# The end of two attentions in a one-core, four-layer kernel: batch 0's join moved into the last head group

## The chip, the cores and the metric

One Trainium2 chip, and one of its cores. The kernel is a single launch that keeps all activations in on-chip memory. The metric is device time in microseconds (us) for one execution; a figure for the kernel is the median of several executions. Engines are called by their short names of the profile: PE (TensorE, matrix products; its two clock levels are 1.2 and 2.4 GHz), PEld (its weight loads), DVE (VectorE), ACT (ScalarE), POOL (GpSimd) and SP (SyncE, which issues most transfers).

## What is computed

The input `x` has 2 batches of 512 positions with 128 features. Four layers follow one another: layer 0 (attention and MLP under adaptive norms), layer 1 (an additive attention), layer 2 (attention and MLP again) and layer 3 (attention with wider heads). The change touches layers 0 and 2, which have 16 heads of 8 values each:

```python
def _attention(x, Wqkv, Wproj, bproj):           # layer 0, causal
    scores = jnp.einsum('bhqd,bhkd->bhqk', q, k) * scale
    scores = jnp.where(causal, scores, -jnp.inf)
    attn = jax.nn.softmax(scores, axis=-1)
    out = jnp.einsum('bhqk,bhkd->bhqd', attn, v)
    return out @ Wproj + bproj
xm = _layernorm(x, g1, be1) * (1.0 + sc_a) + sh_a
x = x + gt_a * _attention(xm, Wqkv, Wproj, bproj)
xm = _layernorm(x, g2, be2) * (1.0 + sc_m) + sh_m
h = jax.nn.gelu(xm @ W1 + b1, approximate=False)
x = x + gt_m * (h @ W2 + b2)
```

Layer 2 has the same form without the causal mask. Everything is float32 at the interface.

## The kernel before

Activations lie transposed: 128 features on the partitions, 512 positions along a row, one tile per batch (`xT`, `xm`, `xc`, `sq`, `rs`). The program is written out by hand for each engine, instruction by instruction; an engine executes its list in that order, and semaphores make it wait for others. Nothing reorders work across engines, so the order in the source is the order of each queue.

**Attention of layers 0 and 2** (`Attention8`, used as `att0` and `att2`). Sixteen heads in two batches are done as 8 groups of 4 heads; groups 0 to 3 are batch 0, groups 4 to 7 are batch 1. For each group PE computes a first set of scores only for their row maxima (`pe_max`, L784 and, causal, L787); DVE reduces each of them (`dve_max`, L963). These first scores go through three PSUM banks in turn, so the matmul number m waits until the maximum number m-3 was taken. `pe_turn` (L795, L797) turns the maxima, ACT copies them (`act_turn`, L991), then `pe_scores` (L813) computes the transposed scores in 6 slots (causal) or 8, ACT takes the exponential of each slot (`act_exp`, L1001), POOL masks the causal diagonal blocks (`pool_mask`, L1040), and `pe_values` (L830) multiplies by the values. ACT copies a group's output to `att_out` (`act_output`, L1006). In steady state (`pe_group`) PE works on the scores of group i, the values of group i-1 and the maxima of group i+1 (the first ones of group i+2) side by side. The last group (`pe_last`) has no maxima left to interleave.

**The join** (`Join8`) finishes the attention for each batch b. `pick` (L1105) gathers denominators and numerators of the batch's four groups in two banks, 4 small matmuls each; ACT turns the denominators into inverses (L1126, L1128); DVE multiplies (`xc`, L1139); `project` (L1111) applies the output weights; DVE adds the gated result to the stream (`xT`, L1143), for which POOL has prepared `xb` (L1132).

**The norm and the MLP** (`LayerNorm`, `Mlp`) follow: `centre` (PE, L495), `square` (ACT, L509), `variance` (PE, L499), `rstd` (ACT, L514 and L517), `apply` (DVE, `xc` L533 and `xm` L536), then four `up` matmuls per batch (L560), Gelu (ACT, L589, after a table load), four `down` matmuls per batch (L565), and DVE's update of the stream (L604). A float32 matmul with 512 columns shows as two rows of the trace (x2), a set of four as x8.

Before the change `pe_last` runs only `pick` of batch 0. `Join8.pe` then runs, in this order: project 0, pick 1, centre 0, project 1, variance 0, centre 1, up(0,0), variance 1, the seven other ups, the downs. `pe_last` ends with a wait for the copy of the last group's output (`out_free`), so that all of `Join8.pe` stands behind that copy. In DVE's list `vectors_dve` (L417 to L424, 18 small instructions that make scales, biases and gates for all layers) stands between layer 0's last maximum and the join. In layer 2 the preparation of layer 3's first weights (`act3_weights`, L1531; `dve3_weights`, L1597) stands between the attention and the join of batch 1 on ACT, and before the join on DVE.

## Time and profile before

| | us |
|---|---|
| Median of 3 executions | 563.72 (562.62 to 564.27) |
| The profiled execution's own time | 560.78 |
| its span, first to last instruction | 559.1 |
| its mean granted PE clock | 0.979 of 2.4 GHz |

| Stretch of the profiled execution | us from the span's start |
|---|---|
| Last head group of layer 0, first scores to end of values | 93.85 to 103.05 |
| Project 0 to the start of batch 1's ups, layer 0 | 103.71 to 117.47 |
| Last head group of layer 2, first scores to end of values | 275.14 to 287.51 |
| Project 0 to the start of batch 1's ups, layer 2 | 289.93 to 305.31 |

The profile comes from one execution. Its page gives each engine's busy time, the costliest groups of instructions and the chain of waits: the work that ended last, followed back from the last instruction through what released each step. The trace behind it can be listed in order of time for each engine, with the idle time ahead of an instruction and the engine that ended it in square brackets. A matmul in a stream overlaps the end of the one ahead, so its row is longer than the time it adds; the chain of waits shows the time added.

### The profile page before, as it was taken

To read this page: it belongs to the slowest core of one execution; us is meant where nothing else is said; L and a number is where in the kernel's file an instruction comes from. 1 tells how busy PE (TensorE), PEld (TensorE's weight loads), DVE (VectorE), ACT (ScalarE), POOL (GpSimd) and SP (SyncE) were. 2 spreads that over 40 slices of the span, in tenths; PEclk is the share of its full clock that TensorE was granted. 3 is DMA by queue.
4 is the path that set the end of the run, shared out by engine and by line. 5 is a ranking of instruction groups with operands and counts; after the bars stand their busy time and mean duration, and the time that the engine had idled before them with its cause. 6 is when DMAs were issued, how large, how long until landed. Compare 5 with 4: busy or idle time off the path is not lost.

```text
span 559.1 us, 8091 instructions
## 1 busy us (share of the span) xinstructions
PE 509.1 (91%) x3155; PEld 179.2 (32%) x3156; DVE 349.8 (63%) x570; ACT 330.7 (59%) x438; POOL 180.8 (32%) x184
## 2 busy tenths in 40 slices
PE   6979999899897769999988869999999999999997
PEld 4534443243342312222213333333333333332233
DVE  6887776228434998999512286777777777772121
ACT  2446667564215356888956565766666667655153
POOL 6034444320000000000202217665666655666120
PEclk9999999999999958999989999999999999999999
DMA  5358000000000321000000000000000000000001
GB/s 190 102 150 254 19 13 2 0 1 0 0 0 0 84 87 39 14 18 25 1 15 1 0 15 0 15 2 15 14 2 15 2 14 2 1 1 0 1 0 38
DMA packets 20823, 16.08 MB, mean 29 GB/s; under 512 B 2305, under 2 KB 19890, under 8 KB 20786
## 3 DMA queue, kind: packets, MB, share of 16 engines
q1 hardware_dynamic: 19298, 13.87, 8.7%
q10 hardware_dynamic: 1488, 1.70, 0.9%
q8 instruction: 25, 0.41, 0.3%
q14 instruction: 12, 0.10, 0.1%
HBM read 10.85 MB, written 4.72 MB: 28 GB/s over the span
## 4 chain that ended last, share of the span: by engine, by line
PE 70%; DVE 15%; ACT 5%; issue 2%; POOL 0%; another core or an unknown queue 0%; DVEq 0%; ACTq 0%
PE ps L1471 11%; DVE neg_max L963 9%; PE ps L1452 8%; PE ps L830 7%; PE ps L784 5%; PE ps L1380 4%; PE ps L565 4%; PE ps L1421 4%; PE ps L813 3%; PE ps L1521 3%; PE ps L560 3%; PE ps L1207 2%; PE ps L1460 2%; PE ps L1192 2%; PE ps L1399 2%
## 5 line engine op out<-in xcount | busy, mean ns | idle before, releaser
L963 DVE TENSOR_REDUCE neg_max<-ps 128x1 bf16<-128x512 f32 (+3 forms) x256 | 133.8, 585 | 19.7 <-PE ps L787 12.4
L1001 ACT ACTIVATE big<-ps 128x1024 f32<-128x1024 f32 (+1 forms) x112 | 103.9, 964 | 33.8 <-PE ps L813 33.3
L1619 DVE TENSOR_REDUCE neg_max<-ps 128x2 bf16<-128x1024 f32 x64 | 78.5, 1229 | 32.3 <-PE ps L1421 32.3
L1551 ACT ACTIVATE big<-ps 128x1024 f32<-128x1024 f32 x64 | 65.4, 1022 | 27.9 <-PE ps L1460 25.9
L1660 POOL TENSOR_TENSOR hid<-hid,big 128x1024 f32<-128x1024 f32 x32 | 75.4, 2355 | 8.3 <-ACT big L1551 6.0
L784 PE MATMUL ps<-k_pad,q_st 64*128 64x512 f16 (+4 forms) x256 | 59.7, 364 | 13.7 <-DVE neg_max L963 11.7
L1471 PE MATMUL ps<-big,w_ada 128*64 128x512 f32 x256 | 69.0, 617 | 1.0 <-DVE big L1630 1.0
L1660 POOL TENSOR_TENSOR hid<-big 128x1024 f32<-128x1024 f32 x16 | 42.0, 2628 | 68.5 <-ACT big L1551 68.5
L830 PE MATMUL ps<-big,v_pad 128*32 128x256 f32 (+3 forms) x656 | 61.3, 456 | 0.5
L1051 POOL COPY v_pad<-v_all 128x128 f32<-128x128 f32 x16 | 4.6, 294 | 160.4 <-PE ps L830 85.7
L813 PE MATMUL ps<-q_exp,k_pad 64*128 64x512 f16 (+3 forms) x256 | 40.8, 361 | 2.3 <-ACT q_exp L991 1.0
L1040 POOL TENSOR_SCALAR_AFFINE_SELECT big<-big 128x256 f32<-128x256 f32 x64 | 25.4, 409 | 49.3 <-ACT big L1001 48.4
L784 PEld LDWEIGHTS ps<-k_pad,q_st 128*128 128x128 f16 (+1 forms) x256 | 19.1, 96 | 68.9 <-DVE neg_max L963 53.0
L1564 ACT ACTIVATE hid<-ps 128x512 f32<-128x512 f32 x16 | 9.6, 598 | 36.9 <-PE ps L1485 36.9
L597 POOL TENSOR_SCALAR xb<-xT,gate_b 128x512 f32<-128x512 f32 x6 | 9.4, 1566 | 59.1 <-DVE xm L536 59.1
L560 PE MATMUL ps<-xm,w_up 128*128 128x512 f32 x48 | 22.6, 603 | 3.8 <-DVE xm L536 3.8
L533 DVE TENSOR_TENSOR xc<-ps,rs 128x512 f32<-128x512 f32 x14 | 9.7, 690 | 25.7 <-ACT rs L517 25.7
L787 PE MATMUL ps<-mask_q,ident 128*128 128x128 f16 x128 | 25.4, 222 | 0.0
L1460 PE MATMUL ps<-k_pad,k_mx 64*128 64x512 f16 x128 | 24.3, 376 | 0.7 <-DVE k_lo L1604 0.7
L604 DVE SCALAR_TENSOR_TENSOR xT<-ps,mods,xb 128x512 f32<-128x512 f32 x6 | 4.5, 750 | 30.7 <-PE ps L565 30.7
L830 PEld LDWEIGHTS ps<-big,v_pad 128*32 128x32 f32 x656 | 14.1, 109 | 28.3 <-ACT big L1001 13.4
L1380 PE MATMUL ps<-k_pad,w_ada 128*128 128x512 f16 x60 | 22.5, 378 | 0.1
(226 smaller groups left out, 804.9 us busy)
## 6 DMA issues: line engine op xcount, KB each, us to landing
k_pad<-stacked SPq DMA_DIRECT2D x56, 32.0 KB, 1.8
w_pair<-in_L_cond_W_qkv SPq DMA_DIRECT2D x8, 192.0 KB, 2.7
stacked<-hid SPq DMA_DIRECT2D x8, 128.0 KB, 2.3
stacked<-q_hi SPq DMA_DIRECT2D x8, 128.0 KB, 2.3
stacked<-k_hi SPq DMA_DIRECT2D x8, 128.0 KB, 2.3
q_st<-stacked SPq DMA_DIRECT2D x2, 384.0 KB, 3.4
w_up<-in_L_cond_W SPq DMA_DIRECT2D x3, 256.0 KB, 4.1
w_down<-in_L_cond_W SPq DMA_DIRECT2D x3, 256.0 KB, 5.0
```

The source lines that it names most:

```text
L560: nc.tensor.matmul(ps[:, 4 * b + m, :], w_up[:, self.layer, m * P:(m + 1) * P], xm[:, b, :], start=True, stop=True).then_inc(self.up_ps, 1)
L784: last = nc.tensor.matmul(dst, q_st[rows, i, t * P:(t + 1) * P], k_pad[rows, i % 3, j, 0:self.seen[t]], start=True, stop=not self.causal)
L813: last = nc.tensor.matmul(ps[:, bank + h, off:off + self.width[k]], k_pad[rows, i % 3, self.k_tile(e + 2 * h), k * P:(k + 1) * P], q_exp[r ...
L830: last = nc.tensor.matmul(ps[VW * j:VW * (j + 1), 7, T - self.width[k] + part * n:T - self.width[k] + (part + 1) * n], v_pad[:, i % 2, k, ...
L963: nc.vector.tensor_reduce(neg_max[:, i % 2, t, at:at + 1], ps[:, self.max_bank(self.together * m + h), 0:self.seen[t]], AX_X, ALU.max, neg ...
L1001: nc.scalar.activation(probs[:, i % 2, e:GH:2, at:at + n], ps[:, bank:bank + 2, 0:n], ACT.Exp, scale=self.scale).then_inc(self.exp_done.se ...
L1380: last = nc.tensor.matmul(ps[:, bank, :], w[:, i, :], x[:, u % NB, :], start=(n == 0), stop=(n == 2))
L1452: nc.tensor.matmul(ps[:, score_bank(k) + h, :], kk[s][rows, keys], qq[s][rows, :], start=(m == 0), stop=False)
L1471: last = nc.tensor.matmul(ps[DW * h:DW * (h + 1), 2, :], v_pair[:, u % VRING, k, DW * h:DW * (h + 1)], probs3[:, u % 2, h, k, :], start=(k ...
L1551: nc.scalar.activation(probs3[:, u % 2, :, k, :], ps[:, bank:bank + 2, :], ACT.Exp, scale=DW ** -0.5).then_inc(exp3_done, 1)
L1619: nc.vector.tensor_reduce(neg_max3[:, u % 2, t, :, 0], ps[:, bank:bank + 2, :], AX_X, ALU.max, negate=True).then_inc(max3_taken, 1)
L1660: nc.gpsimd.tensor_tensor(out=total, in0=probs3[:, u % 2, :, 0, :] if k == 1 else total, in1=probs3[:, u % 2, :, k, :], op=ALU.add).then_i ...
```

## The change

In both attentions `pe_last` now contains batch 0's whole join up to the variance of the norm behind it: pick 0 moves from behind slot 4 to behind slot 1 and the second value set, and project 0, centre 0 and variance 0 are put between the last slots and value sets. `Join8.pe` now starts with pick 1 and puts the four ups of batch 0 beside batch 1's chain: pick 1, up(0,0), up(0,1), project 1, up(0,2), centre 1, up(0,3), variance 1, the four ups of batch 1, the downs. `project` writes bank 6. ACT gets batch 0's inverses behind the third exponential of the last group, batch 0's square behind the sixth, and its `rstd` ahead of the copy of the last group's output. DVE applies batch 0's norm ahead of batch 1's join (`dve_norm`). POOL makes batch 0's `xb` ahead of the last group. For that, `vectors_dve` moves on DVE from behind the last maximum of layer 0 to behind group 5's. Layer 3's first weights are prepared behind batch 0's four Gelus on ACT, and behind the norms on DVE.

PE, layer 0, from the last slots of the last group to the join's start, before (`den_sel` and `num_sel` are pick, `w_o` is project, `centre_mat` is centre):

```order
L813 MATMUL ps<-q_exp,k_pad 128x256 x2
L813 MATMUL ps<-q_exp,k_pad 128x128 x2
L1105 MATMUL ps<-hid,den_sel 32x512 x4
L1105 MATMUL ps<-hid,num_sel 32x512 x4
L813 MATMUL ps<-q_exp,k_pad 128x256 x2
L813 MATMUL ps<-q_exp,k_pad 128x128 x2
L830 MATMUL ps<-big,v_pad 32x512 x4
L830 MATMUL ps<-big,v_pad 32x384 x4
L830 MATMUL ps<-big,v_pad 32x256 x4
L830 MATMUL ps<-big,v_pad 32x128 x4
L1111 MATMUL ps<-xc,w_o 128x512
L1105 MATMUL ps<-hid,den_sel 32x512 x4
```

and the same place now:

```order
L815 MATMUL ps<-q_exp,k_pad 128x256 x2
L815 MATMUL ps<-q_exp,k_pad 128x128 x2
L1128 MATMUL ps<-xc,w_o 128x512
L815 MATMUL ps<-q_exp,k_pad 128x256 x2
L815 MATMUL ps<-q_exp,k_pad 128x128 x2
L832 MATMUL ps<-big,v_pad 32x512 x4
L495 MATMUL ps<-xT,centre_mat 128x512
L832 MATMUL ps<-big,v_pad 32x384 x4
L499 MATMUL ps<-sq,mean_mat 128x512
L832 MATMUL ps<-big,v_pad 32x256 x4
L832 MATMUL ps<-big,v_pad 32x128 x4
L1120 MATMUL ps<-hid,den_sel 32x512 x4
```

Project, centre and variance of batch 0 now stand among the last group's slots and values, and pick 1 is the first thing behind them.

DVE, layer 0, from group 2's maxima on, before (96 maxima are groups 2 to 7):

```order
L963 TENSOR_REDUCE neg_max<-ps 128x1 x96
L417 CAST counts<-counts_i 64x512
L424 TENSOR_SCALAR gate_b<-mods,cols 128x2
L319 TENSOR_SCALAR ln_g<-mods 128x2
L323 SCALAR_TENSOR_TENSOR ln_b<-ln_g,cols,mods 128x2
```

and now:

```order
L968 TENSOR_REDUCE neg_max<-ps 128x1 x64
L417 CAST counts<-counts_i 64x512
L424 TENSOR_SCALAR gate_b<-mods,cols 128x2
L319 TENSOR_SCALAR ln_g<-mods 128x2
L323 SCALAR_TENSOR_TENSOR ln_b<-ln_g,cols,mods 128x2
```

The 32 maxima of groups 6 and 7 now stand behind the small vector instructions instead of ahead of them.

The core of the diff:

```diff
@@ pe_last
-                self.pe_scores(pe, i, 0)
-                self.pe_values(pe, i - 1, 0)
...
-                self.pe_scores(pe, i, 4)
-                pe.wait_ge(*self.out_free.at(NG))
-                join.pick(pe, 0)
+                for s in range(KT):
+                    self.pe_scores(pe, i, s)
+                    self.pe_values(pe, i - 1, s)
+                    if s == 1:
+                        pe.wait_ge(*self.out_free.at(NG))
+                        join.pick(pe, 0)
+                self.pe_scores(pe, i, 4)
+                join.project(pe, 0)
                 self.pe_scores(pe, i, 5)
                 self.pe_values(pe, i, 0)
+                join.norm.centre(pe, 0, join.stream)
                 for s in range(6, self.slots):
                     self.pe_scores(pe, i, s)
-                for k in range(1, KT):
-                    self.pe_values(pe, i, k)
+                    if s == 6:
+                        self.pe_values(pe, i, 1)
+                if self.slots == 6:
+                    self.pe_values(pe, i, 1)
+                join.norm.variance(pe, 0)
+                self.pe_values(pe, i, 2)
+                self.pe_values(pe, i, 3)
                 pe.wait_ge(*self.out_free.at(NGRP))
@@ Attention8.dve
                 for i in range(2, NGRP):
                     for n in range(self.steps):
                         self.dve_max(dve, i, n)
+                    if late and i == NGRP - 3:
+                        late(dve)
@@ Attention8.act
-                for s in range(4):
-                    self.act_exp(act, NGRP - 1, s)
-                self.act_output(act, NGRP - 2)
-                for s in range(4, self.slots):
+                for s in range(3):
                     self.act_exp(act, NGRP - 1, s)
                 join.act(act, 0)
+                self.act_exp(act, NGRP - 1, 3)
+                self.act_output(act, NGRP - 2)
+                self.act_exp(act, NGRP - 1, 4)
+                self.act_exp(act, NGRP - 1, 5)
+                join.norm.square(act, 0)
+                for s in range(6, self.slots):
+                    self.act_exp(act, NGRP - 1, s)
+                join.norm.rstd(act, 0)
                 self.act_output(act, NGRP - 1)
@@ Attention8.pool
                 for i in range(NGRP):
+                    if i == NGRP - 1:
+                        pool.wait_ge(mods_done, N_MODS_DONE)
+                        join.pool(pool, 0)
@@ Join8.pe
-                self.project(pe, 0)
                 self.pick(pe, 1)
-                mlp.norm.centre(pe, 0, self.stream)
+                mlp.up(pe, 0, 0)
+                mlp.up(pe, 0, 1)
                 self.project(pe, 1)
-                mlp.norm.variance(pe, 0)
-                mlp.norm_up(pe, self.stream)
+                mlp.up(pe, 0, 2)
+                self.norm.centre(pe, 1, self.stream)
+                mlp.up(pe, 0, 3)
+                self.norm.variance(pe, 1)
+                for m in range(MLP):
+                    mlp.up(pe, 1, m)
                 mlp.downs(pe, beside)
@@ DVE's list
-                att0.dve(dve, beside=mods_dve)
-                vectors_dve(dve)
-                join0.dve(dve)
-                norm0b.dve(dve)
+                att0.dve(dve, beside=mods_dve, late=vectors_dve)
+                join0.dve_norm(dve)
...
                 att2.dve(dve)
+                join2.dve_norm(dve)
                 dve3_weights(dve, 0)
-                join2.dve(dve)
-                norm2b.dve(dve)
@@ ACT's list
                 att2.act(act, join2)
-                act3_weights(act, 0)
                 join2.act(act, 1)
-                norm2b.act_skewed(act)
-                mlp2.act(act)
+                norm2b.square(act, 1)
+                norm2b.rstd(act, 1)
+                mlp2.act(act, beside=lambda act: act3_weights(act, 0))
```

## Rows read from the trace of the kernel before

**Rows 1.** The page: busy time of the engines, and the chain of waits by engine.

```profile
PE 509.1 (91%) x3155; PEld 179.2 (32%) x3156; DVE 349.8 (63%) x570; ACT 330.7 (59%) x438; POOL 180.8 (32%) x184
...
PE 70%; DVE 15%; ACT 5%; issue 2%; POOL 0%; another core or an unknown queue 0%; DVEq 0%; ACTq 0%
```

**Rows 2.** Chain of waits, layer 0's end: start us, us added, engine and line.

```profile
95.77 0.78 PE ps L830 x8
...
96.82 0.57 PE ps L830 x8
...
97.66 0.35 PE ps L830 x8
...
98.28 1.85 PE ps L1105 x16
...
103.71 1.13 PE ps L1111 x2
104.84 1.04 PE ps L1105 x8
...
117.47 3.70 PE ps L560 x8
```

**Rows 3.** ACT in order of time, layer 0's end: start us, us, instruction.

```profile
100.45 0.81 ACT L1001 ACTIVATE big<-ps 128x768 f32<-128x768 f32 x1 [0.75 <-PE ps L813]
101.16 0.59 ACT L1126 ACTIVATE rs<-ps 128x512 f32<-128x512 f32 x1
101.78 0.63 ACT L1128 ACTIVATE rs<-rs 128x512 f32<-128x512 f32 x1
...
110.03 0.69 ACT L514 ACTIVATE rs<-ps,eps 128x512 f32<-128x512 f32 x1 [1.65 <-PE ps L499]
```

**Rows 4.** DVE in order of time, layer 0's join and norm.

```profile
102.54 0.69 DVE L1139 TENSOR_TENSOR xc<-ps,rs 128x512 f32<-128x512 f32 x1 [7.30 <-ACT rs L1128]
104.88 0.75 DVE L1143 SCALAR_TENSOR_TENSOR xT<-ps,mods,xb 128x512 f32<-128x512 f32 x1 [1.65 <-PE ps L1111]
...
112.14 0.55 DVE L536 TENSOR_SCALAR xm<-xc,ln_g,ln_b 128x512 f32<-128x512 f32 x1
```

**Rows 5.** PE in order of time, layer 0: up(0,0), which stands ahead of variance 1.

```profile
112.74 1.12 PE L560 MATMUL ps<-xm,w_up 128*128 128x512 f32 x2 [1.64 <-DVE xm L536]
```

**Rows 6.** DVE in order of time: maxima around group 5's last, and the small instructions' ends.

```profile
76.67 2.64 DVE L963 TENSOR_REDUCE neg_max<-ps 128x1 bf16<-128x512 f32 x6 [0.61 <-PE ps L787]
...
91.15 1.16 DVE L963 TENSOR_REDUCE neg_max<-ps 128x1 bf16<-128x384 f32 x2 [0.59 <-PE ps L787]
...
95.02 0.22 DVE L424 TENSOR_SCALAR gate_b<-mods,cols 128x2 f32<-128x2 f32 x1
```

**Rows 7.** PE in order of time: its wait for group 5's last maximum.

```profile
75.06 0.34 PE L784 MATMUL ps<-k_pad,q_st 128*128 128x384 f16 x1 [0.16 <-DVE neg_max L963]
```

**Rows 8.** PE in order of time, layer 2's end: last values, project 0, batch 1's ups.

```profile
284.56 2.95 PE L830 MATMUL ps<-big,v_pad 128*32 128x512 f32 x24
289.93 2.01 PE L1111 MATMUL ps<-xc,w_o 128*128 128x512 f32 x2 [2.41 <-DVE xc L1139]
...
305.31 3.70 PE L560 MATMUL ps<-xm,w_up 128*128 128x512 f32 x8 [0.17 <-DVE xm L536]
```

**Rows 9.** ACT in order of time, layer 2's end: the last two exponentials.

```profile
284.46 1.94 ACT L1001 ACTIVATE big<-ps 128x1024 f32<-128x1024 f32 x2 [0.29 <-PE ps L813]
```

**Rows 10.** DVE in order of time, layer 2's end: layer 3's weights ahead of the join.

```profile
288.62 0.56 DVE L1597 SCALAR_TENSOR_TENSOR w_lo<-w_pair,w_ada 128x384 f16<-128x384 f32 x1 [15.13 <-ACT w_ada L1531]
```

**Rows 11.** Stretches: us, busy PE, PEld, DVE, ACT, POOL (instructions); PEclk, DMA share, GB/s.

```profile
103.70:117.50 13.80, 11.72 (x37) 3.83 (x37) 4.67 (x7) 6.30 (x10) 3.06 (x2) 1.00 0.00 0
288.20:305.30 17.10, 13.29 (x36) 4.07 (x36) 5.83 (x9) 6.66 (x11) 1.57 (x1) 0.90 0.05 13
```

**Rows 12.** Stretches, PE alone: us, PE busy, PEclk (granted clock), DMA share, GB/s.

```profile
290.00:290.50 0.50, 0.50 (x1) 0.50 0.00 0
200.00:201.00 1.00, 0.88 (x4) 0.50 0.74 209
```

More of the change, by code:

```diff
@@ L583, in downs, with act @@
                             beside(pe, b, m)
-            def act(self, act):
+            def act(self, act, beside=None):
                 for b in range(NB):
+                    if b and beside:
+                        beside(act)
                     for m in range(MLP):
@@ L964, in dve_max, with dve @@
                                             AX_X, ALU.max, negate=True).then_inc(self.max_taken.sem, 1)
-            def dve(self, dve, beside=None):
+            def dve(self, dve, beside=None, late=None):
                 proj = self.proj
@@ L1042, in pool_mask, with pool @@
                     last.then_inc(self.masked.sem, 1)
-            def pool(self, pool):
+            def pool(self, pool, join):
                 pool.wait_ge(const_made, 1)
                 for i in range(NGRP):
+                    if i == NGRP - 1:
+                        pool.wait_ge(mods_done, N_MODS_DONE)
+                        join.pool(pool, 0)
                     if i % NG == 0:
@@ L1093, in build_program, with __init__ @@
         class Join8:
-            def __init__(self, layer, index, wo):
-                self.layer, self.index, self.wo = layer, index, wo
+            def __init__(self, layer, index, wo, norm):
+                self.layer, self.index, self.wo, self.norm = layer, index, wo, norm
                 self.picked, self.log, self.inv = sem(f"picked{layer}"), sem(f"den_log{layer}"), sem(f"den_inv{layer}")
@@ L1128, in act, with pool, dve, dve_norm @@
                 nc.scalar.activation(rs[:, b, :], rs[:, b, :], ACT.Exp, scale=-1.0).then_inc(self.inv, 1)
-            def pool(self, pool):
-                for b in range(NB):
-                    nc.gpsimd.tensor_scalar(xb[:, b, :], xT[:, b, :], gate_b[:, self.index, 0, b:b + 1], None,
-                                            ALU.add).then_inc(self.biased, 1)
-            def dve(self, dve):
-                for b in range(NB):
-                    dve.wait_ge(self.picked, 2 * b + 2)
-                    dve.wait_ge(self.inv, b + 1)
-                    nc.vector.tensor_tensor(out=xc[:, b, :], in0=ps[:, 4 * b, :], in1=rs[:, b, :],
-                                            op=ALU.mult).then_inc(self.normed, 1)
-                    dve.wait_ge(self.proj_ps, b + 1)
-                    dve.wait_ge(self.biased, b + 1)
-                    nc.vector.scalar_tensor_tensor(out=xT[:, b, :], in0=ps[:, 4 * b + 2, :],
-                                                   scalar=mods[:, 6 * self.index + 2, b:b + 1], in1=xb[:, b, :],
-                                                   op0=ALU.mult, op1=ALU.add).then_inc(self.stream, 1)
+            def pool(self, pool, b):
+                nc.gpsimd.tensor_scalar(xb[:, b, :], xT[:, b, :], gate_b[:, self.index, 0, b:b + 1], None,
+                                        ALU.add).then_inc(self.biased, 1)
+            def dve(self, dve, b):
+                dve.wait_ge(self.picked, 2 * b + 2)
+                dve.wait_ge(self.inv, b + 1)
+                nc.vector.tensor_tensor(out=xc[:, b, :], in0=ps[:, 4 * b, :], in1=rs[:, b, :],
+                                        op=ALU.mult).then_inc(self.normed, 1)
+                dve.wait_ge(self.proj_ps, b + 1)
+                dve.wait_ge(self.biased, b + 1)
+                nc.vector.scalar_tensor_tensor(out=xT[:, b, :], in0=ps[:, 6, :],
+                                               scalar=mods[:, 6 * self.index + 2, b:b + 1], in1=xb[:, b, :],
+                                               op0=ALU.mult, op1=ALU.add).then_inc(self.stream, 1)
+            def dve_norm(self, dve):
+                for b in range(NB):
+                    self.dve(dve, b)
+                    self.norm.apply(dve, b)
         norm0a = adaptive_norm(0, 0, 0)
@@ L1283, in build_program @@
         att2 = Attention8(2, False, 1.0 / DH, proj2)
-        join2 = Join8(2, 1, w_o2[:, :])
         norm2b = adaptive_norm(4, 1, 1)
+        join2 = Join8(2, 1, w_o2[:, :], norm2b)
         mlp2 = Mlp(1, norm2b, "L2b1")
@@ L1804, in _ @@
                 att0.pe(pe, join0, early=lambda pe: late_mods_pe(pe, 2), beside=mods_pe)
-                pe.wait_ge(w_bulk, 16 * len(weights))
                 join0.pe(pe, mlp0)
@@ L1831, in _ @@
                 join0.act(act, 1)
-                norm0b.act_skewed(act)
+                norm0b.square(act, 1)
+                norm0b.rstd(act, 1)
                 mlp0.act(act)
```

21 lines of the change are left out of this document (8 added, 13 removed).

## The prediction

> **What bounds the kernel now.** I read the page first. PE is busy 91% of the span and carries 70% of the chain of waits, DVE 15% [rows 1], but the change removes no work from either engine; it moves it. So I then read where PE waits at the two places that move: the end of layer 0's attention and that of layer 2's. From project 0 to batch 1's ups layer 0 takes 117.47 - 103.71 = 13.76 us [rows 2], layer 2 305.31 - 289.93 = 15.38 us [rows 8]; PE is busy 11.72 of 13.80 and 13.29 of 17.10 us of the stretches [rows 11]. This is a serial chain PE, ACT, DVE, PE, with some matmuls beside it. Behind it, ups (3.70 us) and downs run without a break, in the same order before and after. So what counts is when batch 1's ups start. All times below are on the clock of the profiled execution (560.78 us, span 559.1). The median of the runs shown, 563.72, is 2.94 above it; I carry that difference over.
>
> **Part 1, batch 1's chain behind the last output.** Now pick 1 is first. Call its start t. From the rows, with 0.04 to 0.1 us from engine to engine: the denominators are there at t+1.1 [rows 2], logarithm 0.6 and inverse 0.63 on ACT [rows 3], DVE's xc 0.69 [rows 4]: project 1 could start at t+3.25. PE reaches it at t+3.57, because pick takes 1.85 us [rows 2] and the two ups 0.86 each (two rows of a stream; an isolated one lasts 1.13). So the ups cost 0.3 there. Then project 1.1, xT 0.8, centre 1.15, square 0.65, variance 1.15, rstd 0.7 + 0.65, xc 0.75 and xm 0.6 [rows 2 to 4]: the ups of batch 1 start at t+11.2. Before, they started 117.47 - 104.84 = 12.63 us behind pick 1, since up(0,0), which waited 1.64 us for xm 0, stood ahead of variance 1 [rows 5]; and project 0 (1.13) stood ahead of pick 1. From project 0's place the chain shrinks from 13.76 to 11.2, a gain of 2.6 us in each layer.
>
> **Part 2, layer 0's last group grows.** What is gained there must be paid ahead of t. Three matmuls, 3 x 0.86 = 2.6 us, move into the last group. There is no PE gap for them, and two new waits come. The second value set ends at 96.55; pick 0 takes PE to 98.40, slot 2 (0.27) to 98.67 [rows 2]. ACT's exponential starts at 98.8, the logarithm 0.71 later, the inverse ends at 100.75 [rows 3], xc at 101.55 [rows 4]: project 0 starts at 101.6. PE's work till then (value set 2, 0.57; slot 3, 0.27; value set 3, 0.35; slot 4, 0.27 [rows 2]) ends at 100.15. **PE idles 1.4 us**, with slot 5 and all values of the last group queued behind project 0. Then project 0.86, slot 5 0.27, values 0.98 [rows 8], centre 0.86, values 0.78 reach 105.4; square lets variance start at 105.5; it ends at 106.4, and the last two value sets at 107.3. ACT has rstd 0 ahead of the output copy: variance's result at 106.65, plus 1.35 us, then the copy of 0.6: t = 108.6. Before, project 0 started at 103.71. So t comes 4.9 us later, the chain is 2.6 shorter, and batch 1's ups start **2.3 us later** (119.8 against 117.5). Bounds: without PE's idle and the copy's delay +0.4; with the old 12.63 us chain +3.8. I take 2.3, which is nearest to the rows.
>
> **Part 3, the small DVE instructions.** They ran from 92.31 to 95.24, 2.93 us [rows 6], with DVE idle 7.30 us behind them before xc 0 [rows 4]: they cost nothing. Now they stand behind group 5's last maximum. PE's wait at 75.06 [rows 7] shows that DVE is just in time there. DVE resumes at 78.0; group 6's first three maxima are already in the three banks and the fourth scores must wait. PE is in order, so group 5's own scores, which follow them, wait too. DVE had 0.61 us of idle there [rows 6], which it now saves: 2.93 - 0.61 = **2.3 us later** for everything behind. Bounds: 1.7 (the idle of 0.59 us ahead of a group's last maxima [rows 6] absorbs as much again) to 2.9. What it buys is POOL's xb 0 early; POOL has slack, so the 1.57 us of that are hidden by PE's work in the last group; uncovered they would delay the masks by at most that.
>
> **Part 4, layer 2's last group.** There are 8 slots, value sets last 2.95/3 = 0.98 us [rows 8] and exponentials 0.97 [rows 9]. The same layout gives project 0 a wait of only 0.45 us, since value sets 2 and 3 and two slots (2.6 us) cover most of the 3.07 us from slot 2's result to xc 0. Two value sets (1.97) also hide rstd (1.35). The group's end moves by 2.6 + 0.45 + 0.2 = 3.25 us, and t is 291.5 where the earlier copy ended at 288.2. Before, however, project 0 only started at 289.93: DVE had layer 3's weights ahead of xc 0, waiting for ACT [rows 10], and PE idled 2.41 us [rows 8]. Now the ups start at 291.5 + 11.2 = 302.7 against 305.31: **2.6 us earlier**. Bounds: 0.5 to 4. Layer 3's weights (0.56 us on DVE [rows 10], about as much on ACT), now behind the fourth Gelu, cost nothing: PE then has batch 1's ups (3.70 us [rows 8]) and all downs to do, and layer 3 starts only behind them.
>
> **Part 5, the granted clock.** Behind those 2.41 us of idle PE ran at half its clock (0.50 at 290.0, i.e. 1.2 GHz [rows 12]). The price is the difference of the two chains, 15.38 - 13.76 = 1.6 us, and it is part of the 2.6 just gained. Behind waits of 1.64 us [rows 5] the rows show no fall. Now, in both layers, all four ups of batch 0 are used up before variance 1, so PE idles from about t+8.2 to t+11.2, 2.9 us, longer than the stretch that led to the fall; ups and downs behind it are PE-bound, so a fall there costs 1.6 us. Each may or may not come; of the 3.2 us I count 2.4 (bounds 0 and 3.2). The Trainium skill, "TensorE: Matmul & The Clock Gate", Part 1, says that the half clock is the default and only activity releases it. By that, filling the joins with ups would be good for the clock. The trace bears out the fall [rows 12], and the work in the change ends before the longest wait.
>
> **Sum.** Layer 0: +2.3 +2.3; layer 2: -2.6; clock +2.4: +4.5 us. 560.78 + 4.5 = 565.3 for an execution like the profiled one, 563.72 + 4.5 = 568.2 for the median. Its own range is 565.4 to 571.2: the clock term's bounds give 565.8 and 569.0, and parts 2 to 4 may be off by about 2 us together.
>
> **Rivals.**
> (a) The joins become PE-bound: the ups fill all gaps and no wait takes their place. The gaps are 13.80 - 11.72 = 2.1 and 17.10 - 13.29 = 3.8 us [rows 11]; all filled, with part 3 still paid, gives -5.9 + 2.3 = -3.6: 560.1, **faster**. It decides by batch 0's xm being ready at pick 1 (it is) and by batch 1's serial chain being no longer than PE's work beside it; 11.2 us against 7.9 us of matmuls speaks against. The Trainium skill, "Perfetto Trace Analysis", Optimization Strategy, advises to interleave regimes with different busiest engines, which is this rival. Chance 0.09.
> (b) The small instructions are swallowed: PE's queue is deep enough in other work. Then 4.5 - 2.3 = +2.2: 565.9. Against it, scores of group 5 stand behind group 6's. Chance 0.10.
> (c) The clock decides for the change: no fall at either join, and the slow stage at the start of layer 2's attention (0.50 at 200 [rows 12]) falls away as well. I price that stage like the join's fall, at 1.6 us, since DVE bounds part of it. 2.1 - 1.6 = +0.5: 564.2, **no change**. Chance 0.12.
> (d) The change doesn't shorten batch 1's chain (12.6 us as before, ups in the way): +1.4 in each layer: 571.0. Chance 0.10.
>
> **Chances.** Forecast 0.59, (a) 0.09, (b) 0.10, (c) 0.12, (d) 0.10. 0.3% (1.7 us) is about what a measurement of this kernel can tell from no change. Faster by more: 0.09, from (a). Within: (c) and a little of (b), 0.14. Slower: 0.77. The range leaves out (a) and the ends of (c) and (d): 563.5 to 571.5.
>
> **What would show it.** In the new profile: a gap of about 2 us in PE's list at group 6's fourth maximum scores near 76, with DVE's maxima as releaser; group 5's scores near 79.3 and not 77.0; PE waiting 1.4 us for xc ahead of project 0 in layer 0 and about 0.5 in layer 2; pick 1 to batch 1's ups 11.2 us in both layers; 2.9 us of idle ahead of those ups, with the granted clock behind it telling part 5. The forecast is wrong if the first gap is absent, if the last value set of layer 0 ends (relative to the last group's first scores) less than 3 us later than before, or if PE stays busy up to batch 1's ups.

## The result, and the profile after

| | changed kernel | kernel before |
|---|---|---|
| Median of 4 executions each, same chip | 568.59 us (567.58 to 571.01) | 563.26 us (562.62 to 564.27) |
| Profiled execution, its own time | 567.58 | 560.78 |
| its span | 565.9 | 559.1 |
| its mean granted PE clock | 0.974 | 0.979 |

The ratio is 1.0099, with a 95% interval of 1.0062 to 1.0137: the change made the kernel **slower by 5.3 us**. The forecast was 568.2. The ratios here and below are not quotients of two medians and leave out executions over 1.5% above the fastest of the same kernel, so they can differ from the medians by some tenths of a per cent. The spans of the two profiled executions differ by 6.8 us, and the parts of this document count that difference out.

The page of the changed kernel, busy times and chain of waits by engine, beside [rows 1]:

```profile
PE 510.7 (90%) x3156; PEld 179.7 (32%) x3156; DVE 350.8 (62%) x570; ACT 330.6 (58%) x438; POOL 180.5 (32%) x184
...
PE 72%; DVE 15%; ACT 6%; SPq 3%; issue 2%; DMA 1%; ACTq 0%; DVEq 0%
```

No engine got more work, and PE's busy time grew by 1.6 of the 6.8 us. Part of that growth is the same matmuls at a lower clock; the rest of the 6.8 us went into waits. So the places have to be read one at a time.

**First place, layer 0 near 76.** DVE in order of time in the changed kernel: the last maxima of group 5, the first and the last of the 18 small instructions, the first maxima of group 6 (compare [rows 6]).

```profile
73.78 1.16 DVE L968 TENSOR_REDUCE neg_max<-ps 128x1 bf16<-128x384 f32 x2 [0.59 <-PE ps L789]
74.86 0.41 DVE L417 CAST counts<-counts_i 64x512 f32<-64x512 int32 x1
...
77.77 0.22 DVE L424 TENSOR_SCALAR gate_b<-mods,cols 128x2 f32<-128x2 f32 x1
78.02 2.21 DVE L968 TENSOR_REDUCE neg_max<-ps 128x1 bf16<-128x128 f32 x6
```

PE in order of time at the same place (compare [rows 7]):

```profile
75.00 0.34 PE L786 MATMUL ps<-k_pad,q_st 128*128 128x384 f16 x1 [0.16 <-DVE neg_max L968]
...
78.37 0.39 PE L786 MATMUL ps<-k_pad,q_st 128*128 128x512 f16 x1 [2.08 <-DVE neg_max L968]
...
79.60 0.93 PE L815 MATMUL ps<-q_exp,k_pad 64*128 64x512 f16 x4
```

PE stands still for 2.08 us until DVE, back from the small instructions, takes a maximum. Group 5's own scores, queued behind that matmul, start at 79.60; in the kernel before they started at 77.03. Their row of four matmuls is also longer, 0.93 us where it was 0.55, and the stretches of PE with the granted clock (third figure) say why:

```profile
78.00:79.00 1.00, 0.62 (x4) 1.00 0.17 43
79.00:80.00 1.00, 0.83 (x4) 0.51 0.00 0
...
82.00:83.00 1.00, 1.00 (x8) 0.78 0.00 0
```

The clock fell to 1.2 GHz behind the wait. What the place costs is read from one group's turn (the transposition of its maxima) to the next. The two turns around it, before (L795) and in the changed kernel (L797):

```profile
75.74 0.39 PE L795 MATMUL ps<-q_st,ident 128*128 128x512 f16 x1
...
84.39 0.39 PE L795 MATMUL ps<-q_st,ident 128*128 128x512 f16 x1
```

```profile
75.68 0.39 PE L797 MATMUL ps<-q_st,ident 128*128 128x512 f16 x1
...
88.23 0.39 PE L797 MATMUL ps<-q_st,ident 128*128 128x512 f16 x1
```

This group took 8.65 us before and 12.55 in the changed kernel: +3.9 us.

**Second place, layer 0's last group and join.** The chain of waits in order of time in the changed kernel (start us, us added, engine and line), beside [rows 2]:

```profile
105.32 1.10 PE ps L1128 x2
106.41 0.27 PE ps L815 x4
106.68 1.00 PE ps L832 x8
107.68 1.05 PE ps L495 x2
108.73 0.78 PE ps L832 x8
109.52 1.07 PE ps L499 x2
...
110.61 0.70 ACT rs L514
...
111.33 0.63 ACT rs L517
111.96 0.48 ACT hid L1013
...
112.49 1.92 PE ps L1120 x16
```

Project 0, centre 0 and variance 0 now stand on the path inside the last group, and behind them `rstd` and the output's copy on ACT. PE in order of time there, with its waits in square brackets (97.69 is the group's first scores, L1120 is pick 1, the row at 123.71 batch 1's ups):

```profile
97.69 0.39 PE L815 MATMUL ps<-q_exp,k_pad 64*128 64x512 f16 x2 [0.68 <-ACT q_exp L998]
...
105.32 1.10 PE L1128 MATMUL ps<-xc,w_o 128*128 128x512 f32 x2 [1.48 <-DVE xc L1158]
...
112.49 1.06 PE L1120 MATMUL ps<-hid,den_sel 128*32 128x512 f32 x8 [1.12 <-ACT hid L1013]
...
119.85 1.12 PE L499 MATMUL ps<-sq,mean_mat 128*128 128x512 f32 x2
123.71 5.22 PE L560 MATMUL ps<-xm,w_up 128*128 128x512 f32 x8 [2.75 <-DVE xm L536]
```

Batch 1's ups wait 2.75 us for `xm` and then take 5.22 us instead of 3.70: half clock again, as the granted clock from 124 to 125 us shows (0.50, behind the engines).

```profile
124.00:125.00 1.00, 1.00 (x2) 0.48 (x2) 0.00 (x0) 1.00 (x3) 1.00 (x1) 0.50 0.00 0
```

The joins as stretches (compare [rows 11]; after the engines, the granted clock), layer 0's from project 0 to batch 1's ups, then layer 2's:

```profile
105.30:123.70 18.40, 14.52 (x72) 4.55 (x72) 4.67 (x7) 8.62 (x14) 4.89 (x7) 0.99 0.00 0
292.10:312.10 20.00, 16.50 (x74) 4.74 (x74) 4.67 (x7) 11.35 (x17) 1.56 (x1) 1.00 0.01 1
```

**Third place, layer 2.** PE in order of time in the changed kernel: project 0, pick 1 and batch 1's ups (compare [rows 8]).

```profile
292.15 1.10 PE L1128 MATMUL ps<-xc,w_o 128*128 128x512 f32 x2 [0.52 <-DVE xc L1158]
...
300.88 1.06 PE L1120 MATMUL ps<-hid,den_sel 128*32 128x512 f32 x8 [0.70 <-ACT hid L1013]
...
312.10 3.70 PE L560 MATMUL ps<-xm,w_up 128*128 128x512 f32 x8 [2.74 <-DVE xm L536]
```

The wait of 2.41 us ahead of project 0 [rows 8] became one of 0.52. The ups wait as long as in layer 0, but here the clock did not fall.

**The account.** Taking the times of PE's turns, of the additive attention's first matmul and of layer 3's first matmul from both profiled executions cuts the program into stages. Before and after, in us:

| Stage | before | after | difference |
|---|---|---|---|
| start to first turn | 29.80 | 30.10 | +0.30 |
| layer 0, the group with the small instructions, turn to turn | 8.65 | 12.55 | +3.90 |
| layer 0's other groups up to the last turn | 54.11 | 53.74 | -0.37 |
| last turn of layer 0 to the additive attention | 35.41 | 39.34 | +3.93 |
| additive attention to layer 2's first turn | 68.65 | 68.66 | +0.01 |
| layer 2, first to last turn | 77.14 | 78.36 | +1.22 |
| last turn of layer 2 to layer 3 | 47.55 | 45.35 | -2.20 |
| layer 3 to the end | 237.75 | 237.75 | 0.00 |

The sum is +6.8, all of the difference in span. Two lines (+3.90 and +3.93) are the slowdown, one (-2.20) is the gain. The +1.22 is a stretch of half clock at the start of layer 2's attention, present in the traces of both kernels ([rows 12] shows one piece of it). In the changed kernel it lasted longer. The same kernel's second trace, below, has the same length for layer 2's turns (78.40 us), other kernels have 75.4 to 77.9, so whether the change has a part in these 1.2 us stays open.

### The profile page after: what moved, and what is told of

It reads as the page before. It is cut to its first block, busy times and chain, and to the rows that moved or that the text cites. A ratio compares the mean times of both kernels' runs of the same rounds, so it can differ in the third digit from the quotient of the medians.

```text
span 565.9 us, 8092 instructions
## 1 busy us (share of the span) xinstructions
PE 510.7 (90%) x3156; PEld 179.7 (32%) x3156; DVE 350.8 (62%) x570; ACT 330.6 (58%) x438; POOL 180.5 (32%) x184
## 4 chain that ended last, share of the span: by engine, by line
PE 72%; DVE 15%; ACT 6%; SPq 3%; issue 2%; DMA 1%; ACTq 0%; DVEq 0%
PE ps L1496 11%; DVE neg_max L968 9%; PE ps L1477 7%; PE ps L832 6%; PE ps L786 4%; PE ps L1405 4%; PE ps L560 4%; PE ps L565 4%; PE ps L1446 4%; PE ps L815 3%; PE ps L495 3%; PE ps L1546 3%; PE ps L1232 2%; PE ps L1485 2%; PE ps L1217 2%; SPq L248 2%
## 5 line engine op out<-in xcount | busy, mean ns | idle before, releaser
L560 PE MATMUL ps<-xm,w_up 128*128 128x512 f32 x48 | 24.4, 637 | 5.7 <-DVE xm L536 5.7
L509 ACT ACTIVATE sq<-ps 128x512 f32<-128x512 f32 x14 | 8.3, 596 | 28.0 <-PE ps L495 28.0
```

What stands on the lines that cost most here:

```text
L560: nc.tensor.matmul(ps[:, 4 * b + m, :], w_up[:, self.layer, m * P:(m + 1) * P], xm[:, b, :], start=True, stop=True).then_inc(self.up_ps, 1)
```

## The experiments

Ten kernels ran, each beside the kernel before on the same chip. A kernel's executions scatter by several us (in the first set the kernel before went from 559.2 to 568.1 over 35 executions), because the clock falls at other places from one execution to the next, and because the start varies: the first turn lies at 29.7 to 35.1 us in the twelve traces, and early groups of layer 0 vary by up to 3.3 us. So each is read twice: the median with its interval, and the length of the stage that the edit touches, which repeats to 0.1 us wherever the clock is the same.

### The changed kernel with the small instructions where they were

```diff
-                att0.dve(dve, beside=mods_dve, late=vectors_dve)
+                att0.dve(dve, beside=mods_dve)
+                vectors_dve(dve)
```

> The changed kernel with one part undone: the 18 small DVE instructions stand behind layer 0's last maximum again, so POOL's batch 0 xb of layer 0 waits for them. Theory (they hold up DVE's maxima, PE waits 2.08 us at group 6's fourth maximum scores, and the clock fell behind that wait): 568.6 - 2.6 = 566.0, and 564.6 where the fall of the clock (1.4) goes too; group 5's first scores 2.6 us earlier, no PE wait there. POOL's 1.57 us and v_pad come about 1.3 us later than in the changed kernel but ahead of the last group's values. Rival (the small instructions are swallowed, the loss is the grown last group and the clock at the ups): within 0.5 of 568.6. Second rival (POOL's late xb now holds up the masks): the values of the last group wait for POOL, and the gain is under 1.

566.9 us (12 executions), ratio 1.0058 (1.0027 to 1.0089) to the kernel before, whose median in this set was 562.69. The median lies just above the expected 564.6 to 566.0. The group took 8.65 us again: the wait of 2.08 us and the fall behind it are gone. From the last group's first scores to batch 1's ups layer 0 still takes 26.06 us (26.02 in the changed kernel, 23.62 before). What the join costs does not come from the small instructions, and POOL's later `xb`, the second rival, takes no more than 0.04. In this execution the ups ran at half clock in both layers; PE in order of time, layer 2:

```profile
308.95 5.40 PE L560 MATMUL ps<-xm,w_up 128*128 128x512 f32 x8 [2.75 <-DVE xm L536]
```

### The kernel before with the small instructions moved

```diff
                     for n in range(self.steps):
                         self.dve_max(dve, i, n)
+                    if late and i == NGRP - 3:
+                        late(dve)
...
-                att0.dve(dve, beside=mods_dve)
-                vectors_dve(dve)
+                att0.dve(dve, beside=mods_dve, late=vectors_dve)
```

> The kernel before with one part of the change alone: the 18 small DVE instructions behind group 5's last maximum. Theory: 563.3 + 2.6 = 565.9, and up to 567.3 with a fall of the clock behind the wait of about 2.1 us. Rival (swallowed): 563.3, within 0.5.

565.84 us (563.64 to 571.17), ratio 1.0062 (1.0025 to 1.0099): this one move is slower by itself. PE in order of time in this kernel shows the same wait to the hundredth, in a program with nothing else of the change:

```profile
80.55 0.39 PE L784 MATMUL ps<-k_pad,q_st 128*128 128x512 f16 x1 [2.08 <-DVE neg_max L963]
```

The group took 12.70 us, +4.05, with the clock fallen as well. Rival (b), that PE swallows the small instructions, is dead: it asks for a group of 8.65 us. In this execution the clock also fell in layer 0's join, though this join is the old one. PE in order of time, up(0,0) behind its old wait of 1.64 us [rows 5], and the granted clock just behind it:

```profile
118.90 1.70 PE L560 MATMUL ps<-xm,w_up 128*128 128x512 f32 x2 [1.64 <-DVE xm L536]
```

```profile
120.00:121.00 1.00, 1.00 (x2) 0.50 0.00 0
```

Layer 0 from its last turn to the additive attention took 36.83 us, 1.4 more than in the kernel before. So the old join is not safe from a fall either; it came in one of the four traces with the old join in layer 0.

### The kernel before with layer 3's first weights behind the joins

```diff
                 att2.act(act, join2)
-                act3_weights(act, 0)
                 join2.act(act, 1)
                 norm2b.act_skewed(act)
-                mlp2.act(act)
+                mlp2.act(act, beside=lambda act: act3_weights(act, 0))
...
-                dve3_weights(dve, 0)
                 join2.dve(dve)
                 norm2b.dve(dve)
+                dve3_weights(dve, 0)
```

> The kernel before with one part of the change alone: layer 3's first weights are prepared behind the fourth Gelu of layer 2 (ACT) and behind the norms (DVE), not ahead of the join. Theory (layer 2's gain comes from the removed wait, 2.41 us of PE idle and the half clock behind it): project 0 starts right behind the copy, 1.7 us earlier, and the 1.6 us of half clock go: 563.3 - 1.7 = 561.6 down to 560.0. PE's wait ahead of project 0 in layer 2 falls from 2.41 to about 0.7 us. Rival (the gain of layer 2 comes from the join inside the last group): 563.3, within 0.5.

562.84 us, ratio 0.9988 (0.9959 to 1.0018): the median missed the expected 560.0 to 561.6, and no gain can be told from it; by the median alone the rival (no gain from this move, 563.3 within 0.5) would stand. The stage decides against that rival. PE in order of time, layer 2:

```profile
296.67 1.10 PE L1113 MATMUL ps<-xc,w_o 128*128 128x512 f32 x2 [0.97 <-DVE xc L1141]
...
310.40 3.70 PE L560 MATMUL ps<-xm,w_up 128*128 128x512 f32 x8 [0.17 <-DVE xm L536]
```

The wait went from 2.41 to 0.97 us, the clock stayed up, and first scores to batch 1's ups took 27.08 us against 30.17: 3.1 less. The changed kernel needs 27.97. So layer 2's gain of 2.2 is this move's 3.1, **less 0.9 that the interleaving costs** there. In the same execution the clock fell twice in the additive attention, which the execution of the kernel before in [rows 1] was spared (72.24 us for that stage against 68.65), so the scatter covers a gain of this size.

### The change in layer 2 alone

Layer 0 as before, layer 2 as in the changed kernel.

```diff
 pe_last
+                if self.causal:
+                    for s in range(KT):
+                        self.pe_scores(pe, i, s)
+                        self.pe_values(pe, i - 1, s)
+                    self.pe_scores(pe, i, 4)
+                    pe.wait_ge(*self.out_free.at(NG))
+                    join.pick(pe, 0)
+                    self.pe_scores(pe, i, 5)
+                    for k in range(KT):
+                        self.pe_values(pe, i, k)
+                    pe.wait_ge(*self.out_free.at(NGRP))
+                    return
...
-                join0.pe(pe, mlp0)
+                join0.pe_before(pe, mlp0)
```

> The change in layer 2 alone, weights of layer 3 included; layer 0's last group, join and small instructions as before. Theory: 563.3 - 2.2 = 561.1 (560 to 562), and not better than the run with the weights alone: the last group grows by 3.3 us and the chain shrinks by 2.5, so about 0.8 to 1.1 us slower than that run at equal clock. Rival (the join inside the last group pays in layer 2): at least 1 us faster than the run with the weights alone.

563.91 us, ratio 0.9997 (0.9961 to 1.0033): the expected 560 to 562 was missed, and the rival (1 us faster than with the weights alone) fell too. Layer 0 took the old 8.65 and 23.62 us, layer 2 27.97, as in the changed kernel. This time its ups fell to half clock, and last turn to layer 3 took 47.05 us, which gives back nearly all of the gain over 47.55. The slowdown of the changed kernel is wholly in layer 0.

### Two of batch 0's ups behind variance 1

```diff
                 mlp.up(pe, 0, 0)
-                mlp.up(pe, 0, 1)
                 self.project(pe, 1)
-                mlp.up(pe, 0, 2)
+                mlp.up(pe, 0, 1)
                 self.norm.centre(pe, 1, self.stream)
-                mlp.up(pe, 0, 3)
                 self.norm.variance(pe, 1)
+                mlp.up(pe, 0, 2)
+                mlp.up(pe, 0, 3)
```

> The changed kernel with two of batch 0's four ups behind variance 1 instead of ahead of it, in both joins (order now: pick 1, up 0, project 1, up 1, centre 1, variance 1, ups 2 and 3, batch 1's ups). Theory (the wait of 2.75 us in front of batch 1's ups lets the granted clock fall): the idle time shrinks to about 1.0 us, pick 1 to batch 1's ups stays near 11.0 to 11.2 us, batch 1's set of ups shows 3.70 us and not 5.22 in both layers, and layer 0's stage from its last turn to the additive attention becomes about 1.5 us shorter than in the changed kernel (39.34 to about 37.8); the median is about 1 to 1.5 us below the changed kernel's. Rival (the fall is drawn by the low density of the whole join, not by the last wait): the set still shows 5.22 us in layer 0 and nothing is gained. Rival (ups late enter the path): batch 1's ups start up to 1.7 us later, at pick 1 + 12.5 or more, and the median is that much above.

567.01 us (12 executions; 562.7 for the kernel before in this set), ratio 1.0083 (1.0047 to 1.0118). PE in order of time, layer 0's join:

```profile
112.89 1.07 PE L1120 MATMUL ps<-hid,den_sel 128*32 128x512 f32 x8 [1.12 <-ACT hid L1013]
...
120.88 1.88 PE L560 MATMUL ps<-xm,w_up 128*128 128x512 f32 x4
123.79 3.70 PE L560 MATMUL ps<-xm,w_up 128*128 128x512 f32 x8 [1.03 <-DVE xm L536]
```

The wait is 1.03 us, the ups start 10.90 us behind pick 1 instead of 11.22 (the 0.3 that the prediction's part 1 put on the ups), and they run at full clock in both layers. Layer 0 from its last turn to the additive attention took 37.48 us against 39.34. In this execution the clock did not fall behind the small instructions' wait either (2.09 us): the group took 11.12 us, +2.47, which is the price of that wait without the clock.

### Three spare matmuls in front of batch 1's ups

```diff
                 self.norm.variance(pe, 1)
+                for _ in range(3):
+                    nc.tensor.matmul(ps[:, 7, :], mean_mat[:, :], sq[:, 1, :], start=True, stop=True)
```

> The changed kernel with three more 512-column matmuls behind variance 1, into a PSUM bank that nothing reads: they fill about 2.6 of the 2.75 us for which PE waits in front of batch 1's ups, in both joins. Nothing else moves. Theory (the idle time alone makes the clock fall): no fall at either set of ups (3.70 us each), pick 1 to batch 1's ups still 11.2 us, layer 0's stage from last turn to additive attention 39.34 to about 37.8. The clock falls at 79 (behind the wait made by the small instructions) and at layer 2's start stay. Median 1 to 1.5 us below the changed kernel's. Rival (the falls come at random, whatever PE does there): a set of 5.22 us in at least one layer, and a median equal to the changed kernel's within 0.5 us.

PE in order of time, layer 0 (L1141 are the spare matmuls):

```profile
120.13 2.74 PE L1141 MATMUL ps<-sq,mean_mat 128*128 128x512 f32 x6
123.04 3.70 PE L560 MATMUL ps<-xm,w_up 128*128 128x512 f32 x8 [0.17 <-DVE xm L536]
```

Locally the theory held: no fall at either set of ups, 11.22 us as before, and 37.82 us for the stage against 39.34. But no gain shows in the whole: the median is 570.06 (6 executions), ratio 1.0145 (1.0096 to 1.0194), and the changed kernel beside it had 1.0113 (1.0034 to 1.0192), an interval that covers nearly all of this one. In the profiled execution the additive attention took 72.35 us instead of 68.66, with two falls of the clock behind waits of under 2 us, at places where the changed kernel waits as well. Whether the spare work only moved the falls elsewhere, or this was scatter, stays open.

### The changed kernel a second time

> The changed kernel itself, a second time, beside the others on the same chip: 1.0099 times the kernel before, so about 568 us if the kernel before is near 563. It tells which stage lengths repeat: the gap of 2.1 us near 76 with the clock fall at 79, pick 1 to batch 1's ups 11.22 us, +2.40 us in layer 0's last group to ups, 27.97 us in layer 2's. If the fall at layer 0's ups comes again (5.22 us) and none at layer 2's, they are set by the program; if they swap, they are of one execution.

571.79 us (6 executions), ratio 1.0113 (1.0034 to 1.0192). PE in order of time:

```profile
82.98 0.39 PE L786 MATMUL ps<-k_pad,q_st 128*128 128x512 f16 x1 [2.08 <-DVE neg_max L968]
...
128.40 5.26 PE L560 MATMUL ps<-xm,w_up 128*128 128x512 f32 x8 [2.75 <-DVE xm L536]
...
316.88 3.70 PE L560 MATMUL ps<-xm,w_up 128*128 128x512 f32 x8 [2.75 <-DVE xm L536]
```

The waits repeat to the hundredth, and so do the falls near 80 and at layer 0's ups; layer 2's ups stayed at full clock again. Layer 0's group took 12.63 us and its last stage 39.37, layer 2's last stage 45.36. The profiled execution (572.36 us) is slower than the first one by its start alone: the first turn lies at 35.11 us, 5.0 later than in the first trace.

### The old order with three small moves

Layer 3's weights as above, variance 1 ahead of up(0,0), and project 0 ahead of the wait for the last copy.

```diff
 norm_up
                 self.norm.centre(pe, 1, stream)
-                self.up(pe, 0, 0)
                 self.norm.variance(pe, 1)
+                self.up(pe, 0, 0)
 pe_last
                     self.pe_values(pe, i, k)
+                join.project(pe, 0)
                 pe.wait_ge(*self.out_free.at(NGRP))
 Join8.project
+                if b == 0:
+                    pe.wait_ge(w_bulk, 16 * len(weights))
 Join8.pe
-                self.project(pe, 0)
                 self.pick(pe, 1)
```

> The kernel before, its attentions and joins in the old order, with three small moves: layer 3's first weights behind the joins, variance 1 ahead of up(0,0), and project 0 ahead of the wait for the last output's copy. Theory (what is worth having in the change is the order around the waits, not the interleaving): first scores of the last group to batch 1's ups goes from 23.62 to about 21.9 us in layer 0 (1.05 from variance 1, 0.7 from project 0) and from 30.17 to about 26.0 in layer 2 (3.1 of it from the weights, as already seen), 3 to 5 us off in all: about 558.5 to 560.5 where the kernel before is 563. Rival (something else takes the place: the ups of batch 0 become the limit, or the falls of the clock move to the joins): 21.9 and 26.0 don't show or sets of ups at half the clock come, and the median is 562 to 563.5.

**558.03 us** (555.94 to 560.93, 12 executions), ratio 0.9930 (0.9901 to 0.9958): faster than both kernels, and a little below the expected 558.5 to 560.5. PE in order of time, layer 2:

```profile
289.40 1.10 PE L1116 MATMUL ps<-xc,w_o 128*128 128x512 f32 x2 [0.97 <-DVE xc L1143]
...
297.58 1.13 PE L499 MATMUL ps<-sq,mean_mat 128*128 128x512 f32 x2 [0.81 <-ACT sq L509]
298.54 7.03 PE L560 MATMUL ps<-xm,w_up 128*128 128x512 f32 x16
```

All eight ups stand in one row with no wait between them: batch 0's four cover batch 1's `rstd` and `xm`, the stretch in which the changed kernel's PE waits 2.75 us. The row hides where batch 1's ups start. Taken as 3.54 us ahead of the first down, as in the kernel before, they start 21.99 us behind the last group's first scores in layer 0 and 25.81 in layer 2 (the changed kernel: 26.02 and 27.97).

### The same without project 0's move

> The faster kernel of the experiments without one of its three moves: layer 3's weights behind the joins and variance 1 ahead of up(0,0), but project 0 behind the wait for the last copy again. Theory (the moves add up, each read off the serial chain): first scores of the last group to batch 1's ups 22.6 us in layer 0 (23.62 less 1.05) and 26.0 in layer 2 (the copy is not what PE waits for there), so about 0.7 us above the kernel with all three: 558.2 to 560.0 beside 562.7 for the kernel before. Rival (project 0's place carried the gain of layer 0): 23.6 us there and 560 to 562.

560.02 us (6 executions; 564.57 for the kernel before in this set, which is 1.9 above the set of the run with all three moves), ratio 0.9890 (0.9833 to 0.9946), so nothing is lost that the medians can tell. Layer 0 took 22.35 us: project 0's place is worth 0.36, half of what I expected, and variance 1 carries 1.27. Layer 2 took 25.80, as with the move.

### The changed kernel with its three side costs taken out

```diff
-                join.norm.rstd(act, 0)
-                self.act_output(act, NGRP - 1)
+                if self.causal:
+                    self.act_output(act, NGRP - 1)
+                    join.norm.rstd(act, 0)
+                else:
+                    join.norm.rstd(act, 0)
+                    self.act_output(act, NGRP - 1)
...
-                att0.dve(dve, beside=mods_dve, late=vectors_dve)
+                att0.dve(dve, beside=mods_dve)
+                vectors_dve(dve)
```

and the two ups behind variance 1 as above.

> The changed kernel with all of its priced losses taken out that leave the interleaving as it is: the small vector instructions behind the last maximum again, two of batch 0's ups behind variance 1, and in layer 0 the last output's copy ahead of rstd 0. Theory (what is left is the interleaving's own cost in the last groups, mostly the 1.48 us for which PE waits for xc 0 and three matmuls that had no gap to go into): the turns of layer 0 are 8.65 us apart throughout, first scores of the last group to batch 1's ups 26.0 less about 1.1 us in layer 0 (24.8 to 25.1; 23.62 in the kernel before, 21.9 in the old order with three small moves), 27.7 in layer 2 (26.0 there); no half-clock ups. Median 563.5 to 565.5, still not below the kernel before. Rival (interleaving pays once its side costs are gone): below 562, and 23.6 us or less in layer 0.

564.57 us (12 executions), ratio 0.9999 (0.9965 to 1.0033) to the kernel before. PE in order of time, layer 0:

```profile
111.68 1.12 PE L560 MATMUL ps<-xm,w_up 128*128 128x512 f32 x2 [0.64 <-DVE xm L536]
...
116.32 1.12 PE L499 MATMUL ps<-sq,mean_mat 128*128 128x512 f32 x2 [0.69 <-ACT sq L509]
117.28 1.88 PE L560 MATMUL ps<-xm,w_up 128*128 128x512 f32 x4
120.19 3.70 PE L560 MATMUL ps<-xm,w_up 128*128 128x512 f32 x8 [1.03 <-DVE xm L536]
```

First scores to batch 1's ups is 25.48 us, 0.4 more than expected, since an earlier pick 1 now meets batch 0's `xm` coming late (0.64). Layer 2 takes 27.64. With the order of matmuls around the waits made as good as I could in both, the interleaved layout stands at 25.48 and 27.64 us, the plain one at 21.99 and 25.81. The rival that interleaving pays once its side costs are gone has fallen. One order was not run, all four ups of batch 0 behind variance 1 in the interleaved layout. It has little left to give: variance 1 starts 7.20 us behind pick 1 here (116.32 - 109.12) and 7.15 in the plain layout (297.58 - 290.43), where all four stand behind it. What separates the two in layer 0 lies ahead of pick 1: it starts 14.41 us behind the group's first scores here and 10.56 in the plain one. The two kernels ran in different sets; the ratios to the kernel before, 0.9999 and 0.9930, have intervals that don't overlap.

## Why the prediction was right, and where it was not

- **Part 1, batch 1's chain: right.** Pick 1 to batch 1's ups was forecast as 11.2 us; it took 11.22 in both layers (112.49 to 123.71, 300.88 to 312.10).
- **Part 2, layer 0's last group: right.** The wait ahead of project 0 was forecast as 1.4 us and was 1.48. Pick 1 was forecast 14.75 us behind the group's first scores (108.6 - 93.85) and started 14.80 behind (112.49 - 97.69). The net was +2.40 against +2.3.
- **Part 3, the small instructions: the mechanism right, the size short.** The wait (2.08 us), its releaser and its place were as forecast, and without the clock it costs 2.47 us against 2.3. But this term, read as "for everything behind", was mis-sized: it measured 3.9 in the first trace and 4.05 in the kernel with this move alone, because the clock fell behind the wait. Part 5 looked for falls only at the ups and counted none here; in the five traces with this wait it came four times (the changed kernel twice, the move alone, the spare matmuls) and stayed away with the late ups.
- **Part 4, layer 2: right in sum, and made of two opposite pieces.** -2.6 was forecast, -2.20 measured, the wait ahead of project 0 0.52 against 0.45. The runs split it: layer 3's weights alone give -3.1, and the interleaving takes back 0.9. The missing 0.4 lies ahead of pick 1, which started 16.75 us behind the group's first scores (300.88 - 284.13) where 16.4 was forecast (291.5 - 275.14). Layer 3's weights behind the fourth Gelu cost nothing, as said: from layer 3's first matmul to the end both kernels take 237.75 us.
- **Part 5, the clock: the sum about right, its split not.** Of 3.2 us possible at the two joins I counted 2.4. In both traces of the changed kernel the fall came in layer 0 (5.22 and 5.26 us for the set, +1.5) and not in layer 2. Over all traces with this join it came in layer 0 in three of three (the changed kernel twice, the small instructions back) and in layer 2 in two of four. The part also took from [rows 5] that a wait of 1.64 us brings no fall; in the kernel with the small instructions moved it brought one at that place. So not all of the 1.5 can be put down to the longer wait.
- **The total.** The four terms of the sum add up to 4.4, not 4.5, and their bounds give a lower end near 563.8, not 565.4; neither slip changes the range at the prediction's end, 563.5 to 571.5. For the profiled execution +4.5 was forecast and 6.8 measured. The other 2.3 are part 3's size (+1.6), the longer stage of half clock at layer 2's start (+1.2, which the sum had no term for), part 4 (+0.4) and part 2 (+0.1), less 0.9 for the clock at the joins. The median's difference was +5.3: forecast 568.2, measured 568.59. That the median lies so near owes something to scatter, since the profiled execution of the kernel before lies 2.5 us under its median (560.78 and 563.26), that of the changed kernel only 1.0 under.
- **The rivals.** (a), joins bound by PE, fell: PE waits 2.75 us in each. The prediction tied it to the advice of the Trainium skill, "Perfetto Trace Analysis", Optimization Strategy, to interleave regimes in which the most-contended engine differs. Here it does not differ: PE is the busiest engine in the last group of layer 0 (8.91 of 9.20 us, which leaves no gap for three matmuls) and in its join (11.72 of 13.80 [rows 11]). The runs show what interleaving costs where that condition is missing; they don't test the advice. (b) fell by the kernel with that move alone. (c), the clock deciding for the change, did not come: the slow stage at layer 2's start was in the trace of every kernel. (d) fell: 11.22, not 12.6.

## What to carry to other kernels

A serial chain can be moved into a busy group only at the price of that group's gaps: where the group's engine has none, each instruction counts in full, and a wait inside the group holds all that is queued behind it. Independent work is worth most behind the chain's last matmul, under the longest stretch of other engines' work, not as early as it can go; here one swapped pair of lines gave 1.3 us, while the larger rebuild cost 2.4 in layer 0. Small instructions that "cost nothing" do so at the place where their engine is idle, and the first thing to read before moving them is which engine is just in time at the new place.

## What the runs showed of the hardware that I had not expected

- Equal waits don't bring equal clocks. Behind 2.75 us PE ran at half clock in layer 0 in three traces; in layer 2 it ran at full clock in two traces and at half in two others. In one execution the same eight rows took 5.22 us in layer 0 and 3.70 in layer 2. Behind the small instructions' wait it fell in four traces (2.08 us in both of the changed kernel), and in the fifth, with late ups and 2.09 us, it did not.
- It also falls behind waits of under 2 us. Behind 1.64 us it fell in layer 0's old join in one trace of four. In the kernel with spare matmuls PE waited 1.79 us in the additive attention and the clock was down within about a us of it; the changed kernel has the same wait and stayed up. PE in order of time, kernel with spare matmuls:

```profile
180.42 3.32 PE L495 MATMUL ps<-xT,centre_mat 128*128 128x512 f32 x4 [1.79 <-DVE xT L536]
```

and the changed kernel, where the same four rows take 2.37 us and not 3.32:

```profile
182.62 2.37 PE L495 MATMUL ps<-xT,centre_mat 128*128 128x512 f32 x4 [1.79 <-DVE xT L536]
```

- The start of layer 2's attention runs at half clock in every trace, for 17 to 24 us in sum; in both traces of the changed kernel that was 1.2 to 1.3 us dearer than in the kernel before, with the same program there.
